# Grouped attention: a head's rotation sum, a score-turn bank and the last group's order moved; one GpSimd power moved

**Profiler page.** One profiled execution on the slowest core, in us unless ns is written; L12 is line 12 of the kernel. 1 busy time (PEld: TensorE's weight loads), 2 busy tenths in 40 slices (PEclk: granted clock), 3 DMA queues, 4 the chain that ended last, 5 costly groups with the idle time before them and its releaser, 6 DMA issues.

```text
span 1681.6 us, 22246 instructions
## 1 busy us (share of the span) xinstructions
PE 1602.4 (95%) x9380; PEld 1156.9 (69%) x9380; DVE 1003.3 (60%) x1328; ACT 470.8 (28%) x682; POOL 567.4 (34%) x402
## 2 busy tenths in 40 slices
PE   8979989999989999999999999998999999899998
PEld 2264437888658877788787878877755466568786
DVE  5987765223552665564555646554762379786765
ACT  4140012000422334233432323332101456531010
POOL 3907642221244334131432313231132054462211
PEclk9989979999989999999999999999999999999999
DMA  3000032100200211011010110100210121500000
GB/s 127 1 1 0 1 123 79 50 0 32 100 13 0 85 41 63 20 44 38 26 38 26 63 38 26 38 1 1 104 49 1 26 53 28 193 1 13 13 13 13
DMA packets 18019, 66.55 MB, mean 40 GB/s; under 512 B 1440, under 2 KB 9760, under 8 KB 13312
## 3 DMA queue, kind: packets, MB, share of 16 engines
q1 hardware_dynamic: 17920, 65.12, 11.2%
HBM read 58.82 MB, written 2.10 MB: 36 GB/s over the span
## 4 chain that ended last, share of the span: by engine, by line
PE 80%; DVE 12%; ACT 3%; issue 2%; POOL 2%; DMA 1%; SPq 0%; DVEq 0%; ACTq 0%; POOLq 0%
PE banks L270 47%; PE banks L264 27%; PE banks L399 2%; DVE arena L442 2%; PE banks L1913 1%; DVE arena L1434 1%; DVE grouped_split L1466 1%; PE banks L2186 1%; PE banks L1320 1%; DVE arena L234 1%; DVE arena L1421 1%; DVE window L483 1%; ACT arena L1537 1%; ACT arena L1536 1%; POOL up_lo L859 1%
## 5 line engine op out<-in xcount | busy, mean ns | idle before, releaser
L270 PE MATMUL banks<-grouped_split 128*128 128x512 f32 x1536 | 367.4, 395 | 6.8 <-DVE grouped_split L1466 6.1
L270 PEld LDWEIGHTS banks<-grouped_split 128*128 128x128 f32 x1536 | 284.7, 189 | 70.0 <-DVE grouped_split L1466 9.3
L1603 POOL TENSOR_TENSOR arena<-arena,attn_tables 128x512 f32<-128x512 f32 x80 | 102.1, 1281 | 312.7 <-ACT arena L1537 312.7
L270 PE MATMUL banks<-experts_split 128*128 128x512 f32 (+1 forms) x792 | 181.6, 392 | 1.9 <-DVE experts_split L630 1.9
L270 PEld LDWEIGHTS banks<-experts_split 128*128 128x128 f32 (+1 forms) x792 | 146.5, 185 | 36.4 <-issue 2.5
L1421 DVE TENSOR_TENSOR arena<-banks,attn_tables 128x512 f32<-128x512 f32 x80 | 54.7, 684 | 129.9 <-ACT arena L1537 129.9
L264 PE MATMUL banks<-arena 128*128 128x64 f32 (+2 forms) x698 | 111.9, 313 | 14.7 <-DVE arena L1434 6.8
L264 PEld LDWEIGHTS banks<-arena 128*128 128x128 f32 x698 | 96.5, 196 | 36.3 <-issue 27.7
L660 DVE SCALAR_TENSOR_TENSOR arena<-banks,experts,arena 128x512 f32<-128x512 f32 x64 | 47.6, 750 | 106.8 <-PE banks L270 106.8
L1434 DVE TENSOR_TENSOR arena<-arena 128x512 f32<-128x512 f32 x80 | 70.5, 881 | 54.6 <-POOL arena L1603 54.5
L509 POOL TENSOR_TENSOR window<-window 128x1024 f32<-128x1024 f32 x32 | 75.7, 2368 | 73.9 <-DVE window L483 73.9
(11 more groups left out here) (289 smaller groups left out, 2961.3 us busy)
## 6 DMA issues: line engine op xcount, KB each, us to landing
grouped<-in_attn SPq DMA_DIRECT2D x16, 1024.0 KB, 5.0
experts<-in_expert SPq DMA_DIRECT2D x8, 1024.0 KB, 4.8
linear<-in_ffn SPq DMA_DIRECT2D x1, 4096.0 KB, 13.3
grouped<-in_attn SPq DMA_DIRECT2D x8, 512.0 KB, 3.6
dense<-arena SPq DMA_DIRECT2D x16, 256.0 KB, 4.3
dense<-in_w SPq DMA_DIRECT2D x1, 3584.0 KB, 12.0
dense<-in_attn SPq DMA_DIRECT2D x1, 3072.0 KB, 13.5
dense<-in_w SPq DMA_DIRECT2D x1, 2688.0 KB, 10.2
```

Source lines behind the costliest of these rows:

```text
L270: s = pe.matmul(dst, lhsT=lhsT[i], rhs=rhs[j], start=(k == 0 and x == 0), stop=(k == n - 1 and x == 2))
L1603: g_.tensor_tensor(rot, rot, SIN[:, h * HALF:(h + 1) * HALF], ALU.mult).then_inc(rot_sin.sem, 1)
```

**Old kernel.**

| what | value |
|---|---|
| median of 3 runs | 1675.38 us (1674.85 to 1675.93) |
| the profiled execution, its own time | 1682.93 us |
| its span | 1681.6 us |
| TensorE busy | 1602.4 us, 95% of the span |
| VectorE busy | 1003.3 us, 60% |
| GpSimd busy | 567.4 us, 34% |
| ScalarE busy | 470.8 us, 28% |
| chain that ended last: TensorE | 80% of the span |
| mean granted TensorE clock, 1166 to 1174 us / 1174 to 1192 us | 1.00 / 0.81 |

**Task.**

```python
x = x + _L1_xattn_ref(_layernorm(x), ctx, ctx)           # linear attention
x = x + _L1_ffn_ref(_layernorm(x), ...)                  # its layer norm is "norm 3"
x = x + _L2_xattn_ref(_layernorm(x), ctx, ctx, pos, mask, Wq, Wk, Wv, Wo)

def _L2_xattn_ref(query, key, value, ...):               # 16 x 64 rows, H 32, KVH 8, D 128
    q = q * cos + _rotate_half(q) * sin
    k = k * cos + _rotate_half(k) * sin
    scores = jnp.einsum('bhqd,bhkd->bhqk', q, k) / jnp.sqrt(jnp.float32(D))
    scores = jnp.where(mask == 0, -1e9, scores)
    attn = jax.nn.softmax(scores, axis=-1)
    x = jnp.einsum('bhqk,bhkd->bhqd', attn, v)
    return x.transpose(0, 2, 1, 3).reshape(nb, q_len, H * D) @ Wo
```

**Modification.** Four edits. (1) Query head 3 of the first half leaves the ring and uses bank 7 from the second group on, with the waits that this bank needs. (2) In all groups but the last VectorE adds query head 3 before it takes the next group's keys, and makes all four low parts afterwards. (3) In the last group VectorE frees the banks of heads 2 and 3 before it adds either, and adds both before the low parts. (4) GpSimd's first power of norm 3 moves from `c == 2` of the loop over mixed blocks to between the low parts of the down weights, and the second one from `c == 3` to `c == 2`.

```diff
         for k in range(4):
             low_of(downs, DOWN, down_hi, down_lo, k)
+            if k == 1:
+                m.rsqrt_half(g, 3, 0)
         for c in range(DC):
-            if c >= 2:
-                m.rsqrt_half(g, 3, c - 2)
+            if c == 2:
+                m.rsqrt_half(g, 3, 1)
...
-    ring = [u for u in uses if u[1] == 0 or u[0] != "k" and (u[0], *u[2:]) != ("q", 0, 0)]
+    ring = [u for u in uses if u[1] == 0 or u[0] != "k" and (u[0], *u[2:]) not in (("q", 0, 0), ("q", 3, 0))]
...
     def place(u):
-        return at_ring[u] % NB if u in at_ring else 6 if u[0] == "q" else 4 + u[2]
+        return at_ring[u] % NB if u in at_ring else 6 + u[2] // 3 if u[0] == "q" else 4 + u[2]
...
             elif u not in at_ring:
-                pe.wait_ge(*turn_out(4 * u[1] - 3))
+                pe.wait_ge(*turn_out(4 * u[1] - 3 + u[2]))
...
+                if h == 0 and k == 1 and g:
+                    vector_has(pe, ("q", g, 3, 0))
...
             rotary(("q", g, 1, 1))
             softmax_sum(g, 0)
-            rotary(("q", g, 2, 1))
-            rotary_cos(("q", g, 3, 1))
             if nxt:
+                rotary(("q", g, 2, 1))
+                rotary(("q", g, 3, 1))
                 rotary_cos(("k", g + 1, 0, 0))
-            apply_low(g, 0, range(2))
-            rotary_add(("q", g, 3, 1))
-            apply_low(g, 0, range(2, 4))
+            else:
+                rotary_cos(("q", g, 2, 1))
+                rotary_cos(("q", g, 3, 1))
+                rotary_add(("q", g, 2, 1))
+                rotary_add(("q", g, 3, 1))
+            apply_low(g, 0)
             if nxt:
                 rotary_add(("k", g + 1, 0, 0))
```

**Estimate beforehand.** TensorE was taken to bound the attention, its short waits counting nearly in full: 4.9 + 5.0 + 3.9 + 1.9 + 1.0 = 16.7 us, less 1.2 us for the collision, gave 1659.9 us, between 1656.5 and 1665.5.

**Effect.** The kernel now needs 0.9% less time.

The changed kernel takes 1659.31 us (median of 6 runs, 1657.15 to 1667.69), against 1675.91 us before (6 runs): a ratio of 0.991 with a 95% interval of 0.9885 to 0.9934, so faster by 16.6 us.

A forecast was written before the change was run, and what follows sets the result against it.

The forecast's parts named there:

- The bank for query head 3: Seven groups with a successor: bank 7 removes TensorE's wait for the first low part of the weighted values, 4.9 us.
- The addition ahead of the keys: Seven groups with a successor: adding query head 3 sooner removes TensorE's wait for that addition, 5.0 us.
- the collision with GpSimd: Attention groups: head 3's addition falls into GpSimd's 5.14 us of weight splitting and delays its second half, 1.2 us off.
- The last group: Last attention group: TensorE's waits of 2.6 and 1.8 us nearly go, 0.5 us stays, giving 3.9 us.
- the clock: Last group's 32 score products: without the idle stretch they run at full speed, 3.8 instead of 5.67 us, giving 1.9 us.
- The first power of norm 3: Before the fourth block: the 1.00 us power leaves the path to the scaling on which TensorE waits 4.7 us, 1.0 us.
- The way to no gain: Seven groups: addition and splitting delay each other, TensorE waits about 3 us for weights in each, 21 us, ending near 1680 us.

**Why the prediction was right, and where a step was off.**

The forecast was 1659.9 us, the time is 1659.31 us. The main cause was the one named: in the attention TensorE is the only engine without slack, the change removed its short waits, and they came off in full or a little more. Measured between the same TensorE instructions in both profiles, 10.4 us went in the seven groups that have a successor, 6.4 us in the last group and 0.5 us at norm 3, the layer norm ahead of the fourth block: 17.2 us together, where the forecast had 8.7, 5.8 and 1.0, or 15.5 us net. So two of the three parts erred low and one high, and they didn't cancel. That the time lies within 0.6 us of the forecast is in part luck: the medians fell by 16.6 us, and the six runs of the changed kernel spread over 10.5 us.

**The bank for query head 3, forecast 4.9 us.** Held, a little low. The forecast had TensorE waiting for the first low part of the weighted values in each of the seven groups, as query head 3 took its bank from the ring. With query head 3 put back in the ring alone the seven groups took 5.2 us more, 504.69 against 499.46 us, and the seven waits returned. Together with the addition, undone by itself below, that is 10.0 of the 10.4 us.

**The addition ahead of the keys, forecast 5.0 us less 1.2 us for the collision with GpSimd.** The forecast let VectorE add query head 3 sooner, so that TensorE needn't wait with its scores, and took something off because the addition would then hold up GpSimd's splitting of the next weights. The mechanism was right on both sides, the net was mis-sized: with this order alone put back the groups took 4.8 us more, not 3.8. The collision is real. The addition reads two operands from SBUF and took 2.06 us beside GpSimd's weight pieces, which grew from 5.15 to 5.60 us, and the nine products of TensorE that need them grew from 2.33 to 2.61 us, 0.28 us for each of seven groups or 2.0 us where the forecast had 1.2. But the wait it replaced had cost more than its printed 0.73 us: from the start of the nine products to the scores 3.06 us passed with the old order and 2.45 us with the new one, where nine products at 0.23 us need 2.1 us. The loss fell from 1.0 to 0.36 us for each group, what the collision costs included. The Trainium skill, GPSIMD Engine Reference, Specifications, says that GpSimd shares its SBUF interfaces with VectorE and contends with VectorE instructions of two SBUF inputs; the trace agrees, with 2.06 us against 0.69 us for an addition that met no GpSimd work, while the multiplication by the cosine, which reads one operand from PSUM, kept 0.68 us beside the same pieces.

**The last group, forecast 3.9 us for waits and 1.9 us for the clock.** The forecast was that two waits, of 2.6 and 1.8 us, would nearly go, and with them the fall of TensorE's clock behind them. Waits right, clock low. With the last group's order alone put back the group took 6.2 us more. With the same old order and constant products that filled TensorE's two waits it took 2.5 us less than without them, and the granted clock stayed at 1.00 over the 18 us behind the waits instead of a mean of 0.81, so the clock is worth 2.5 us and the waiting 3.7 us. The step that was mis-sized is that the forecast counted only the 32 score products, which went from 5.67 to 3.76 us; the 48 products behind them had also run partly at the lower of the two levels, 1.2 GHz, for 12.28 instead of 11.2 us. Not all of that second part came back: TensorE now waits 0.6 us for the second softmax, which at the full clock is no longer covered by the products it runs beside. The Trainium skill, TensorE: Matmul & The Clock Gate, Part 1, says that a monitor gates TensorE's clock by how busy it has been; the run with filled waits agrees, as nothing but TensorE's work in the waits was changed.

**The first power of norm 3, forecast 1.0 us.** This step failed: the change gave 0.5 us in the changed kernel, and 0.7 us with the powers moved alone. TensorE did begin its transposes of the normalised rows earlier: its wait for the first scaling fell from 4.72 to 3.70 us. But the two powers had kept GpSimd's last low part clear of VectorE's fifth scaling; now that scaling took 0.90 us instead of 0.53 us, and each later transpose waits for VectorE. The forecast followed the path to the first scaling only, and the path to the next products runs through all eight. Another 0.17 us went behind them, between the first product of the gate and the block's 468 products (10.66 instead of 10.49 us). In both profiles products stood 0.43 us apart at first, at the lower level of the clock, and 0.23 us later.

**The way to no gain**, 3 us of waiting for the weight pieces in each group, came to 0.28 us for each group.

**What to carry to other kernels.**

When one engine is busy 95% of the time and its waits are short and repeat, sum them by what ends them: each is a term, and undoing the edits one by one here gave 5.2, 4.8 and 6.2 us. Size such a wait by the starts of the instructions on both sides, not by the printed idle time, and look at what ran at a lower clock behind a longer one. Where a piece of work is moved, list what its old place had kept apart: both moves here put a VectorE operation beside GpSimd's and gave a part back.

**What the runs showed of the hardware.**

Two short waits can cost TensorE more than their length. In the last group waits of 2.6 and 1.8 us, with 2.0 us of work between them, were followed by a mean granted clock of 0.81 over 18 us in each of three profiles, and filling them with useless products gave back 2.5 us.

The clock also falls without any difference in the code. Behind the attention the same 242 products took 51.76 us before and 58.37 us in the kernel with query head 3 back in the ring, though both had the same 1.1 us wait ahead of them. The first stretch of that block (columns as in the stretches above), with a clock of 1.00 in the kernel before and 0.61 in the other:

```profile
1217.80:1230.00 12.20, 12.19 (x76) 9.54 (x77) 5.96 (x16) 0.63 (x1) 0.00 (x0) 1.00 0.50 210
```

```profile
1197.60:1210.00 12.40, 12.40 (x66) 11.88 (x67) 2.72 (x11) 0.00 (x0) 0.00 (x0) 0.61 0.49 203
```

What makes it fall there in some executions and not in others was not tried. The spread of the times goes with the clock: the ten runs of that kernel with query head 3 back in the ring lay between 1661.28 us at a mean clock of 0.989 and 1672.55 us at 0.982.
